# Latent attention of an early-fusion block: two of four heads get their maxima subtracted on GpSimd and one exp, and the copies of turned probabilities move to ScalarE

**Profiler page.** One profiled execution on the slowest core, in us unless ns is written; L12 is line 12 of the kernel. 1 busy time (PEld: TensorE's weight loads), 2 busy tenths in 40 slices (PEclk: granted clock), 3 DMA queues, 4 the chain that ended last, 5 costly groups with the idle time before them and its releaser, 6 DMA issues.

```text
span 3499.5 us, 61147 instructions
## 1 busy us (share of the span) xinstructions
PE 2749.4 (79%) x20957; PEld 1886.5 (54%) x20957; DVE 2435.5 (70%) x6063; ACT 1604.8 (46%) x5581; POOL 955.9 (27%) x1063
## 2 busy tenths in 40 slices
PE   3668888888888888869999999999999983888000
PEld 2435555555555555546666666666666662666000
DVE  3558788887888878836777777777777765766333
ACT  2337666676766666623333333333333331777000
POOL 0000000000000000022333333333333332666777
PEclk9979999999999999979999999999999985999555
DMA  7110000110001100034444444444444441555555
GB/s 191 34 31 25 25 25 25 32 29 25 25 25 31 30 25 25 21 91 137 144 155 144 148 155 149 145 153 152 144 147 146 145 129 55 175 179 181 163 169 162
DMA packets 241954, 349.18 MB, mean 100 GB/s; under 512 B 40155, under 2 KB 202519, under 8 KB 237423
## 3 DMA queue, kind: packets, MB, share of 16 engines
q1 hardware_dynamic: 199151, 263.87, 24.6%
q0 software_dynamic: 39360, 79.55, 7.9%
q10 hardware_dynamic: 3136, 1.84, 0.2%
HBM read 189.13 MB, written 155.96 MB: 99 GB/s over the span
## 4 chain that ended last, share of the span: by engine, by line
PE 17%; DMA 14%; DVE 10%; POOL 7%; issue 6%; SPq 1%; ACT 1%; DVEq 0%; POOLq 0%
PE wide L1860 7%; DMA arena<-h_rows 6%; POOL arena L784 5%; DMA arena<-routed_rows,rowi 2%; DMA expert_queries<-arena 2%; POOL arena L752 2%; DMA arena<-expert_queries,qidx 2%; PE wide L1896 2%; DVE arena L1418 1%; DVE arena L1416 1%; DMA arena<-expert_rows,ypos_u 1%; DVE arena L1415 1%; PE bank_p L1867 1%; DVE stA L1430 1%; PE wide L2028 1%
## 5 line engine op out<-in xcount | busy, mean ns | idle before, releaser
L860 ACT ACTIVATE arena<-arena 128x165 f32<-128x165 f32 x1536 | 646.0, 424 | 225.9 <-DVE arena L1223 225.7
L1217 DVE TENSOR_TENSOR arena<-wide,decay 128x990 f32<-128x990 f32 x256 | 302.5, 1182 | 181.3 <-PE wide L1711 180.1
L703 POOL COPY arena<-arena 128x192 f32<-128x192 f32 x128 | 40.9, 351 | 1179.7 <-DVE arena L1239 1179.7
L1860 PE MATMUL wide<-ow,arena 128*110 128x256 f32 x1536 | 349.8, 385 | 8.8 <-DVE arena L1418 5.6
L1860 PEld LDWEIGHTS wide<-ow,arena 128*110 128x110 f32 x1536 | 267.1, 177 | 79.9 <-DVE arena L1418 17.5
L1223 DVE TENSOR_REDUCE arena<-arena 128x6 f32<-128x990 f32 x256 | 300.0, 1172 | 0.1
L860 ACT ACTIVATION_READ_ACCUMULATOR arena<-arena 128x1 f32 x1536 | 290.6, 189 | 0.0
L752 POOL DMA_INDIRECT arena<-expert_queries,qidx x192 | 199.9, 1041 | 191.2 <-DMA expert_queries<-arena 145.4
L1867 PE MATMUL bank_p<-qw,arena 128*110 128x512 f32 x384 | 201.0, 649 | 56.5 <-DVE arena L1317 56.5
L756 POOL TENSOR_TENSOR rsB<-veB,neghalf 110x3 f32<-110x3 f32 x32 | 49.0, 1531 | 616.5 <-DVE veB L1471 616.5
L784 POOL DMA_INDIRECT arena<-expert_rows,ypos_u x192 | 197.3, 1028 | 67.0 <-issue 54.8
(11 more groups left out here) (270 smaller groups left out, 6373.9 us busy)
## 6 DMA issues: line engine op xcount, KB each, us to landing
expert_queries<-arena SPq DMA_DIRECT2D x96, 440.0 KB
masks<-onehot_rows SPq DMA_DIRECT2D x32, 1320.0 KB, 8.0
rel_span<-arena SPq DMA_DIRECT2D x64, 493.5 KB, 3.8
expert_rows<-arena SPq DMA_DIRECT2D x180, 128.0 KB
arena<-h_rows SPq DMA_DIRECT2D x64, 330.0 KB
h_rows<-arena SPq DMA_DIRECT2D x32, 330.0 KB
arena<-rel_span SPq DMA_DIRECT2D x128, 82.5 KB
resid_rows<-resid SPq DMA_DIRECT2D x32, 330.0 KB
```

The costliest lines, as they stand in the source:

```text
L860: last = nc.scalar.activation(row, row, ACT.Exp, bias=lmax[:, place, 3 * (j % 2) + s:3 * (j % 2) + s + 1], scale=1.0, accum_out=sums[:, s, ...
L1217: nc.vector.tensor_tensor(lsc[:, place].rearrange("p s (h k) -> p h s k", h=2), both, same, ALU.mult).then_inc(ls_taken, 1)
L1860: i = mm(ACC[j // 2][0:TT, (j % 2) * D:(j % 2 + 1) * D], lhs(j), rhs, start=seq_start and j != 1, stop=last_, skip_group_check=True)
```

**Old kernel.**

| what | value |
|---|---|
| time, median of 3 runs (lowest to highest) | 3506.21 us (3501.12 to 3517.81) |
| the profiled execution: its own time, its span | 3501.35 us, 3499.5 us |
| mean granted TensorE clock | 0.923 of full speed |
| busy over the span: PE, DVE, ACT, POOL | 79%, 70%, 46%, 27% |
| first 175 us (patches): PE, DVE, ACT, POOL busy | 91.75, 80.35, 50.32, 11.44 us |
| 1475 to 2990 us (mixture of attention): the same | 1341.12, 1061.31, 508.64, 519.70 us |

**Computes.**

```python
def _L0_attn_ref(x, W_q, W_k, W_v, W_o, W_down_kv, W_up_k, W_up_v):
    ...
    latent_kv = (k + v) @ W_down_kv
    k_rec = (latent_kv @ W_up_k).reshape(b, s, H, HD).transpose(0, 2, 1, 3)
    v_rec = (latent_kv @ W_up_v).reshape(b, s, H, HD).transpose(0, 2, 1, 3)
    ...
    scores = jnp.einsum('bhqd,bhkd->bhqk', qh, k_rec) / math.sqrt(d)
    ...
    scores = scores * decay[None, None, :, :]
    attn = jax.nn.softmax(scores, axis=-1)
    out = jnp.einsum('bhqk,bhkd->bhqd', attn, v_rec)
    out = out.transpose(0, 2, 1, 3).reshape(b, s, d)
    return out @ W_o
...
h = h + _L0_attn_ref(_layernorm(h, axis=-1), ...
```

**Patch.** GpSimd adds the negated maxima to the scores of the first two heads of a step; ScalarE then takes one exp over their 990 columns, without sums, and VectorE sums these rows one step later. The other two heads keep their six exps with sums. ScalarE copies five of the six turned groups, VectorE one. ScalarE also does the normalization of the pair after next (VectorE prepares its shift). The order of the work within a step changes on ScalarE, VectorE and GpSimd; TensorE's order stays.

```diff
...
@@ -690,6 +691,9 @@
             def early_root(p):
 
                 pool.wait_ge(avar_ready, at(pool, p + 1))
+                if p:
+                    pool.wait_ge(axn_ready, at(pool, p))
+                    pool.sem_inc(pool_turn, 1)
                 nc.gpsimd.tensor_tensor(rs[:, :], ve[:, :], neghalf[0:TT, 0:3], ALU.pow).then_inc(arstd_ready, 1)
 
             def spread_sums(n, g, k):
@@ -704,14 +708,26 @@
                                                  columns(rsum[:, :, 8 * g + 4 * sub:8 * g + 4 * sub + 4], HD))
                 last.then_inc(rsx_ready, 1)
 
+            def shift_rows(n, t):
+
+                pool.wait_ge(lmax_ready, at(pool, n * (2 * QUADS) + 2 * t + 1))
+                rows = lsc[:, 2 * (t % 2)].rearrange("p s (h k) -> p h s k", h=2)
+                most = columns(lmax[:, 2 * (t % 2), :].rearrange("p (h s) -> p h s", h=2), SEQ)
+                nc.gpsimd.tensor_tensor(rows, rows, most, ALU.add).then_inc(lshift_ready, 1)
+
             def latent_pair(n, par, k):
 
-                if k is None or k >= 1:
-                    spread_sums(n - 1, 1, k and k - 1)
-                if k is None or k < pairs:
-                    spread_sums(n, 0, k)
-                if k is None or k + 2 < pairs:
-                    early_root(n + 2)
+                now = k is None or k < pairs
+                before_ = k is None or k >= 1
+                for t in range(QUADS):
+                    if t == 1 and before_:
+                        spread_sums(n - 1, 1, k and k - 1)
+                    if t == 3 and now:
+                        spread_sums(n, 0, k)
+                        if k is None or k + 2 < pairs:
+                            early_root(n + 2)
+                    if now:
+                        shift_rows(n, t)
 
             early_root(0)
             early_root(1)
@@ -845,22 +861,42 @@
                     last = nc.scalar.copy(head_places(v_main[par], 128, sub), PJ[:, :].rearrange("p (q j b d) -> p q j b d", q=4, j=4, b=2)[:, :, :, sub])
                 last.then_inc(lv_ready, 1)
 
-            def latent_turned(n, t):
-
-                act.wait_ge(lt_done, at(act, n * (QUADS * GROUP) + (t - 1) * GROUP + 1))
-                nc.scalar.copy(lpm[:, (t + 3) % 2 * 4, :], TURN[0][:, 0:WIDE]).then_inc(lt_act, 1)
+            def latent_turned(n, t, i):
+
+                act.wait_ge(lt_done, at(act, n * (QUADS * GROUP) + (t - 1) * GROUP + i + 1))
+                q = (t + 3) % 2
+                if i in (2, 5):
+                    o, b = lpr[:, 2 * q + i // 3, :], TURN[i % 2][0:2 * REM, 0:WIDE]
+                else:
+                    o, b = lpm[:, 4 * q + i - i // 3, :], TURN[i % 2][:, 0:WIDE]
+                nc.scalar.copy(o, b).then_inc(lt_act, 1)
+
+            def shifted_exp(n, t):
+
+                act.wait_ge(lshift_ready, at(act, n * QUADS + t + 1))
+                rows = lsc[:, 2 * (t % 2)].rearrange("p s w -> p (s w)")
+                nc.scalar.activation(rows, rows, ACT.Exp, bias=0.0, scale=1.0).then_inc(lprob_ready, 1)
 
             def latent_exp(n, t, j):
 
-                if j % 2 == 0:
-                    act.wait_ge(lmax_ready, at(act, n * (2 * QUADS) + 2 * t + j // 2 + 1))
-                place = 2 * (t % 2) + j // 2
+                if j == 2:
+                    act.wait_ge(lmax_ready, at(act, n * (2 * QUADS) + 2 * t + 2))
+                place = 2 * (t % 2) + 1
                 for s in range(3):
                     row = lsc[:, place, s, (j % 2) * SEQ:(j % 2 + 1) * SEQ]
                     last = nc.scalar.activation(row, row, ACT.Exp, bias=lmax[:, place, 3 * (j % 2) + s:3 * (j % 2) + s + 1], scale=1.0,
                                                 accum_out=sums[:, s, 4 * t + j:4 * t + j + 1])
                 last.then_inc(lprob_ready, 1)
 
+            def early_normalized(p, par, k):
+
+                act.wait_ge(anb_ready, at(act, p + 1))
+                if k >= 1:
+                    act.wait_ge(axn_tran, at(act, p * 2))
+                for j in range(3):
+                    last = nc.scalar.activation(xn[:, j, :], ha[:, par, j, :], ACT.Identity, bias=nb[:, j:j + 1], scale=rs[:, j:j + 1])
+                last.then_inc(axn_ready, 1)
+
             def take_context(n, g, k):
 
                 if k is None or k + g >= 1:
@@ -875,15 +911,17 @@
                 before_ = k is None or k >= 1
                 ahead = k is None or k + 1 < pairs
                 for t in range(QUADS):
-                    if (t >= 1 and now) or (t == 0 and before_):
-                        latent_turned(n, t)
+                    turned = (t >= 1 and now) or (t == 0 and before_)
+                    if turned:
+                        latent_turned(n, t, 0)
+                        latent_turned(n, t, 1)
                     if ahead:
                         if t == 1:
                             take_query(n + 1, 1 - par, 0)
                         if t == 3:
                             take_key(n + 1, 1 - par, 3)
-                    if now:
-                        latent_exp(n, t, 0)
+                    if turned:
+                        latent_turned(n, t, 2)
                     if ahead:
                         if t == 0:
                             early_features(n + 1, 0)
@@ -891,29 +929,34 @@
                             take_query(n + 1, 1 - par, 1)
                         if t == 2:
                             take_key(n + 1, 1 - par, 1)
-                    if now:
-                        latent_exp(n, t, 1)
+                    if turned:
+                        latent_turned(n, t, 4)
                     if t == 1 and before_:
                         take_context(n - 1, 1, k and k - 1)
                     if t == 3 and now:
                         take_context(n, 0, k)
+                    if turned:
+                        latent_turned(n, t, 5)
+                    if now:
+                        shifted_exp(n, t)
                     if ahead:
                         if t == 0:
                             early_features(n + 1, 1)
                         if t == 1:
                             take_latent(n + 1)
+                            take_key(n + 1, 1 - par, 0)
                         if t == 2:
                             take_key(n + 1, 1 - par, 2)
                     if now:
                         latent_exp(n, t, 2)
-                    if ahead:
-                        if t == 1:
-                            take_key(n + 1, 1 - par, 0)
-                        if t == 2:
-                            take_values(n + 1, 1 - par)
+                    if t == 2 and ahead:
+                        take_values(n + 1, 1 - par)
                     if now:
                         latent_exp(n, t, 3)
-
+                    if t == 3 and (k is None or k + 2 < pairs):
+                        early_normalized(n + 2, par, n + 2)
+
+            early_normalized(0, 0, 0)
             early_features(0, 0)
             early_features(0, 1)
             take_query(0, 0, 0)
...
@@ -1188,11 +1232,15 @@
                 dve.wait_ge(ha_in[par], at(dve, p * (LOADS // 2) + LOADS - par * (LOADS // 2)))
                 variance(ha[:, par], avar_ready)
 
-            def early_normalized(p, par, k):
-
-                if k is None or k >= 1:
-                    dve.wait_ge(axn_tran, at(dve, p * 2))
-                normalized(arstd_ready, p + 1, ha[:, par], xn, axn_ready)
+            def early_shift(p):
+
+                dve.wait_ge(arstd_ready, p + 1)
+                nc.vector.scalar_tensor_tensor(out=nb[:, :], in0=mv[:, :, 0], scalar=-1.0, in1=rs[:, :], op0=ALU.mult, op1=ALU.mult).then_inc(anb_ready, 1)
+
+            def row_sums(n, t):
+
+                dve.wait_ge(lprob_ready, at(dve, n * (3 * QUADS) + 3 * t + 1))
+                link(nc.vector.tensor_reduce(sums[:, :, 4 * t:4 * t + 2], lsc[:, 2 * (t % 2)].rearrange("p s (h k) -> p s h k", h=2), AX.X, ALU.add))
 
             def remainder_values(p, par):
 
@@ -1227,15 +1275,12 @@
 
                 dve.wait_ge(lt_done, at(dve, n * (QUADS * GROUP) + (t - 1) * GROUP + i + 1))
                 q = (t + 3) % 2
-                if i in (2, 5):
-                    o, b = lpr[:, 2 * q + i // 3, :], TURN[i % 2][0:2 * REM, 0:WIDE]
-                else:
-                    o, b = lpm[:, 4 * q + i - i // 3, :], TURN[i % 2][:, 0:WIDE]
-                nc.vector.tensor_copy(o, b).then_inc(lt_dve, 1)
+                nc.vector.tensor_copy(lpm[:, 4 * q + i - i // 3, :], TURN[i % 2][:, 0:WIDE]).then_inc(lt_dve, 1)
 
             def reciprocals(n, g):
 
-                dve.wait_ge(lprob_ready, at(dve, n * HEADS + 8 * g + 8))
+                dve.wait_ge(lprob_ready, at(dve, n * (3 * QUADS) + 6 * g + 6))
+                linked()
                 nc.vector.reciprocal(rsum[:, :, 8 * g:8 * g + 8], sums[:, :, 8 * g:8 * g + 8]).then_inc(rsum_ready, 1)
 
             def context(n, g):
@@ -1261,30 +1306,25 @@
                 ahead = k is None or k + 1 < pairs
```

(46 more changed lines are left out.)

**Estimate beforehand.** No single engine fills the latent loop, so the order of waits decides its 32 pairs of some 40 us. About +4 us a pair, +130 us in all, somewhat less for overlap, gave 3615 us, range 3530 to 3690.

**Outcome.** Run time went up by 8.6%.

The changed kernel takes 3811.14 us (median of 4 runs, 3802.68 to 3815.28) against 3512.01 us: 1.0864 times the time before, 95% interval 1.0832 to 1.0897. All of the 299 us are in the latent loop.

The account below looks back on a forecast made before the run.

Parts of the forecast that it names:

- VectorE's relief: Latent loop: VectorE drops four copies per step and three normalization operations per pair, adds one reduction per step, about 1172 ns.
- The sum of the waits: Latent loop, per pair: steps 0 and 2 +1.2 us each, step 1 +1 and +2, step 3 gains 1.2.
- Step 1: Latent loop: first turned copy behind the previous exps (+1 us); latent copy behind turned copies, context copy, long exp (+2).
- net about +4 us a pair, +130 us in all: Latent loop, 32 pairs: the total of the four steps' changes, with somewhat less taken as some waits overlap.
- The engine prices: Latent loop: long exp estimated 1.2 us, VectorE's added reduction about 1172 ns, GpSimd's add has slack even at 3 us.
- The other side: Latent loop: latent copy and context not waited for, pair loses about 2.5 us, 3425 us; faster by over 0.5%: 0.18.

**Why the forecast had the right sign and too small a size.**

The main cause: VectorE multiplies the attention context later in the step, TensorE idles for it twice a pair (1.99 and 1.12 us), and with this and waits of about 1.1 us for ScalarE, TensorE's granted clock falls from 1.00 to 0.83 in the loop (300 to 1400 us). At the lower clock matmuls take longer: eight of the products with the values 0.78 instead of 0.47 us. Of the 299 us that the change costs, 200.9 are the clock: with idle matmuls, whose results nobody reads, put into the waits, and every wait left in place, the changed kernel took 3610.24 instead of 3811.14 us, at a granted clock of 1.00 from 300 to 1400 us.

- Direction: right. The forecast was slower, because the order of VectorE's and ScalarE's work opens waits of TensorE that outweigh VectorE's relief.
- The sum of the waits, forecast at +4 us a pair and 130 us in all: right in kind, about a third too large. The context came 1.85 us later in step 0, as forecast (1.8). In those executions that had the full clock, the four steps of a pair grew by 0.8, 1.5, 1.6 and -0.9 us (forecast 1.2, 3, 1.2, -1.2), together +3.0 us; the changed kernel with idle matmuls in its waits shows 99.6 us (3610.24 against 3510.66 for the kernel before, timed beside it). Step 1 was overrated: the first turned copy and the latent copy came later as described, but held TensorE up for about 1.1 us each.
- The step that failed: "net about +4 us a pair, +130 us in all" priced the waits as idle time alone and took all of TensorE's work at the clock of the kernel before. It also took a little off because waits would overlap. In fact each pair lost another 49.45 - 42.90 = 6.55 us to the clock (its mean length in the changed kernel, and with idle matmuls in the waits), twice what the waits cost. The profile before gave no plain warning: its 0.98 for the loop comes nearly all from the first 75 us, and from 250 us on it shows 1.00.
- The engine prices held: the long exp took 1034 ns (1.2 us estimated), the sum of rows 1181 (1172 taken), GpSimd's add 1843 (at most 3 us allowed), and the exp never waited for it.
- The other side, that VectorE's relief would shorten the steps and give 3425 us: it did not come even without the late context and the low clock. With the context multiplied early again, and the clock held up by idle matmuls, the kernel took 3512.45 us, 1.0019 (1.0000 to 1.0037) times the kernel before. Steps 0 and 3 are 0.9 us shorter each, step 1 is 1.6 and step 2 0.35 us longer: the waits for VectorE's copies became waits for ScalarE's copies.
- The late context suffices by itself: with it alone put into the kernel before, without the rest of the change, that kernel took 3836.66 us, 1.0943 times. With the context early again the changed kernel took 3618.71 us. The 106 us that were left are again the clock, which idle matmuls brought back; the waits that they filled are mostly for ScalarE's copies, so the new division of work is not free without such filling.

The Trainium skill, in "TensorE: Matmul & The Clock Gate", Part 1: The HAM clock gate, describes two states, 1.2 and 2.4 GHz, chosen by how busy TensorE has recently been. The trace agrees: within one step 2 the granted clock was 1.00 until a wait of 1.12 us ended and 0.50 after it, and it was 1.00 from 300 to 1400 us when matmuls of no use stood in the waits. By that rule the forecast needed a second term.

What stays open is which waits take the clock down. Equal waits are followed by the low clock in most pairs, not in all (3 of 29 executions of step 2 and 9 of 29 of step 0 kept the full clock). Nor does the length of a single wait decide: 20 us before the fall behind 1.12 us a wait of 1.99 us had left the clock at 1.00, and the kernel before, at 1.00, waited up to 1.4 us once a pair for VectorE's sum behind the output projection (total between 300 and 1500 us, times, longest):

```profile
PE bank_g L1765 <- DVE arena L1253: 42.6, 31, 1.4
```

No run here was made to tell them apart.

**What to carry to other kernels.**

Where the granted clock is near full, price new waits twice: once as idle time, and once as the risk that the matmuls behind them run at half the clock; here the second price was twice the first. Before moving an instruction on a relieved engine, look for the engine that is waiting for it: two lines of VectorE's order were worth 192 us, while the whole new division of work, with the context early and the clock held, changed the time by 0.2%. Idle matmuls in the waits are a cheap experiment that separates clock from waiting, if each filling is shorter than its wait.

**What the runs showed of the hardware.**

The clock fell without a long pause: between 300 and 1500 us no wait of TensorE in the changed kernel was above 2.0 us, and one fall came right behind a wait of 1.12. One exp over 990 columns took 1034 ns where six of 165 columns start about 0.42 us apart, near 2.5 us in all. GpSimd's add over 128x990 took 1843 ns, 1.56 times VectorE's product of that shape, and VectorE's products, half of which run beside such an add, were no slower (1183 against 1182 ns). The Trainium skill's "GPSIMD Engine Reference", section 3.1 Elementwise, gives 1.96 for an add of 2048 columns; the measured ratio at 990 columns, with one operand repeated along the row, is smaller.
